# GpSimd's quantisation in quarters and its subln product in halves, in an attention and ternary feed-forward kernel

## The diff under test

The three passes of a weight are made over four pieces of 512 columns in turn, and `w_ready` counts pieces. The product is made over two halves of 512 columns, each once its half of the activation is there, and `actg_done` counts halves. All values are the same.

```diff
+PIECES = 4
...
                 if b == 0:
-                    pe.wait_ge(w_ready, 2)
+                    pe.wait_ge(w_ready, 2 * PIECES)
...
-                    pe.wait_ge(w_ready, 3)
+                    pe.wait_ge(w_ready, 3 * PIECES)
...
                 if b >= 2:
-                    dve.wait_ge(actg_done, b - 1)
+                    dve.wait_ge(actg_done, 2 * (b - 1))
...
             def gained_max(b):
-                dve.wait_ge(actg_done, b + 1)
+                dve.wait_ge(actg_done, 2 * (b + 1))
...
             def ternary(w):
-                a = w_raw[:, w, :]
+
                 pool.wait_ge(w_scale_done, w + 1)
-                pool.tensor_scalar(a, a, w_scale[:, w:w + 1], ROUND, ALU.mult, ALU.add).then_inc(w_rounded, 1)
-                pool.wait_ge(w_rounded, w + 1)
-                pool.tensor_scalar(a, a, ROUND + 1.0, ROUND - 1.0, ALU.min, ALU.max).then_inc(w_clamped, 1)
-                pool.wait_ge(w_clamped, w + 1)
-                pool.tensor_scalar(w_int[:, w, :], a, -ROUND, 1.0, ALU.add, ALU.mult).then_inc(w_ready, 1)
+                for c in range(PIECES):
+                    at = slice(c * WCOLS // PIECES, (c + 1) * WCOLS // PIECES)
+                    a = w_raw[:, w, at]
+                    pool.tensor_scalar(a, a, w_scale[:, w:w + 1], ROUND, ALU.mult, ALU.add).then_inc(w_rounded, 1)
+                    pool.wait_ge(w_rounded, PIECES * w + c + 1)
+                    pool.tensor_scalar(a, a, ROUND + 1.0, ROUND - 1.0, ALU.min, ALU.max).then_inc(w_clamped, 1)
+                    pool.wait_ge(w_clamped, PIECES * w + c + 1)
+                    pool.tensor_scalar(w_int[:, w, at], a, -ROUND, 1.0, ALU.add, ALU.mult).then_inc(w_ready, 1)
...
-            def gain_act(b):
-                pool.wait_ge(act_done, 2 * b + 2)
-                if b >= 2:
+            def gain_act(b, c):
+                pool.wait_ge(act_done, 2 * b + c + 1)
+                if c == 0 and b >= 2:
                     pool.wait_ge(y_round_done, b - 1)
-                pool.tensor_tensor(acts_g[b % 2][:, :], act[b % 2][:, :, :].rearrange("p c i -> p (c i)"), gain[:, :], ALU.mult
-                                   ).then_inc(actg_done, 1)
+                half = slice(c * HALF, (c + 1) * HALF)
+                pool.tensor_tensor(acts_g[b % 2][:, half], act[b % 2][:, c, :], gain[:, half], ALU.mult).then_inc(actg_done, 1)
...
                     cube(r)
-                    gain_act(r)
+                    gain_act(r, 0)
+                    gain_act(r, 1)
```

## The computation

```python
def activation_quant(x):
    scale = 127.0 / jnp.clip(jnp.max(jnp.abs(x), axis=-1, keepdims=True), EPS, None)
    return jnp.clip(jnp.round(x * scale), -128.0, 127.0) / scale

def weight_quant(w):                       # to -1, 0, 1 times the mean
    scale = 1.0 / jnp.clip(jnp.mean(jnp.abs(w)), EPS, None)
    return jnp.clip(jnp.round(w * scale), -1.0, 1.0) / scale

def subln(x, g):
    var = jnp.mean(jnp.square(x), axis=-1, keepdims=True)
    return x * jax.lax.rsqrt(var + LN_EPS) * g
...
gate = bit_linear(x, w_gate)               # both operands quantised
up = bit_linear(x, w_up)
activated = up * jnp.square(jax.nn.relu(gate))
activated = subln(activated, subln_weight)
return bit_linear(activated, w_down)
```

## The kernel as it stood

| | |
|---|---|
| median of three runs | 171.01 us |
| the profiled execution | 169.57 us, span 167.8 us |
| mean granted TensorE clock in it | 0.928 |
| busy: PE, DVE, ACT, POOL | 122.0, 107.5, 103.2, 63.1 us |
| weight passes on POOL (one of the three lines) | x3, 1972 ns each |
| subln products on POOL | x8, 2350 ns each |
| maxima of the product on DVE | x8, 1208 ns each |
| roundings of x on DVE | x8, 1349 ns each |

### Profiler output for the unedited kernel

One profiled execution on the slowest core, in us unless ns is written; L12 is line 12 of the kernel. 1 busy time (PEld: TensorE's weight loads), 2 busy tenths in 40 slices (PEclk: granted clock), 3 DMA queues, 4 the chain that ended last, 5 costly groups with the idle time before them and its releaser, 6 DMA issues.

```text
span 167.8 us, 2843 instructions
## 1 busy us (share of the span) xinstructions
PE 122.0 (73%) x886; PEld 67.4 (40%) x886; DVE 107.5 (64%) x225; ACT 103.2 (62%) x205; POOL 63.1 (38%) x106
## 2 busy tenths in 40 slices
PE   0360976989979699879699999974476658664373
PEld 0130524647436346455354644432152343342241
DVE  0150787666655756636858691339996998997641
ACT  3130043667798358787456878778929877877520
POOL 2873079200000660000950000109875667667800
PEclk9999999999999969999879999999969987999755
DMA  4987773274765614622602201200000000010000
GB/s 131 312 274 216 242 225 92 68 217 148 234 192 172 205 57 133 213 84 95 207 3 95 98 6 23 103 0 2 0 6 31 0 31 31 0 37 31 33 31 31
DMA packets 16223, 17.24 MB, mean 103 GB/s; under 512 B 1344, under 2 KB 12112, under 8 KB 16208
## 3 DMA queue, kind: packets, MB, share of 16 engines
q1 hardware_dynamic: 16208, 17.06, 32.9%
HBM read 12.26 MB, written 4.73 MB: 101 GB/s over the span
## 4 chain that ended last, share of the span: by engine, by line
PE 42%; issue 14%; DMA 13%; DVE 13%; ACT 7%; POOL 6%; SPq 3%; DVEq 0%; ACTq 0%
PE psum L356 8%; PE psum L368 8%; PE psum L343 8%; POOL acts_g L880 6%; PE psum L512 4%; DMA image<-zt 4%; DMA w_raw<-wd_t 3%; PE psum L324 3%; PE psum L327 3%; DMA w_raw<-wu_t 2%; DVE neg_max L666 2%; DVE y_int_t L781 2%; DMA wq<-wq_t 2%; DMA stack<-image 2%; SPq L239 2%
## 5 line engine op out<-in xcount | busy, mean ns | idle before, releaser
L666 DVE TENSOR_REDUCE neg_max<-psum 128x2 f32<-128x512 f32 x64 | 42.7, 687 | 26.5 <-PE psum L343 26.2
L541 ACT ACTIVATE probs<-psum 128x512 f32<-128x512 f32 x64 | 37.4, 595 | 15.6 <-PE psum L356 15.1
L343 PE MATMUL psum<-stack 96*128 96x256 bf16 x128 | 28.0, 311 | 5.0 <-DMA stack<-image 3.9
L356 PE MATMUL psum<-stack 99*128 99x256 bf16 x128 | 26.5, 294 | 3.3 <-ACT probs L541 2.8
L880 POOL TENSOR_TENSOR acts_g<-act,gain 128x1024 f32<-128x1024 f32 x8 | 18.8, 2350 | 12.7 <-issue 5.8
L829 POOL TENSOR_SCALAR w_raw<-w_raw,w_scale 128x2048 f32<-128x2048 f32 x3 | 5.9, 1972 | 43.4 <-DVE w_scale L700 43.4
L368 PE MATMUL psum<-probs,v_sb 128*32 128x256 f32 x256 | 21.1, 406 | 0.0
L490 PE MATMUL psum<-w_int,x_int_t 128*128 128x512 bf16 x64 | 16.7, 407 | 0.9 <-ACT x_int_t L618 0.9
L885 POOL TENSOR_TENSOR tok<-tok 128x1 f32<-128x1 f32 x40 | 8.0, 199 | 24.7 <-DMA gain<-subln 20.9
L343 PEld LDWEIGHTS psum<-stack 96*128 96x128 bf16 x128 | 13.4, 109 | 9.6 <-DMA stack<-image 5.2
L512 PE MATMUL psum<-w_int,y_int_t 128*128 128x256 bf16 x64 | 11.6, 342 | 7.5 <-DVE y_int_t L781 7.5
(11 more groups left out here) (71 smaller groups left out, 182.9 us busy)
## 6 DMA issues: line engine op xcount, KB each, us to landing
stack<-image SPq DMA_DIRECT2D x32, 192.0 KB, 2.9
image<-zt SPq DMA_DIRECT2D x16, 128.0 KB, 2.7
image<-zt SPq DMA_DIRECT2D x8, 192.0 KB, 2.9
w_raw<-wg_t SPq DMA_DIRECT2D x2, 512.0 KB, 5.2
w_raw<-wu_t SPq DMA_DIRECT2D x2, 512.0 KB, 5.3
w_raw<-wd_t SPq DMA_DIRECT2D x2, 512.0 KB, 5.2
out<-out_sb SPq DMA_DIRECT2D x8, 128.0 KB, 1.7
x_all<-x SPq DMA_DIRECT2D x1, 768.0 KB, 7.8
```

Of the source, the lines that this page charges most:

```text
L343: mm = pe.matmul(SC[h % 2][:, q * T:(q + 1) * T], two[0:KZ, STAT, h % HH, q * P:(q + 1) * P], two[0:KZ, MOV, h % HH, :], start=True, stop= ...
L356: mm = pe.matmul(LG[h % 2][:, k * T:(k + 1) * T], two[0:KL, STAT, h % HH, k * P:(k + 1) * P], two[0:KL, MOV, h % HH, :], start=True, stop= ...
L541: act_e.activation(probs[:, h, :, :].rearrange("p k q -> p (k q)"), LG[h % 2], ACT.Exp, scale=SCALE).then_inc(probs_done, 1)
L666: dve.tensor_reduce(neg_max[:, h, :], SC[h % 2].rearrange("p (q k) -> p q k", q=TT), AX_X, ALU.max, negate=True).then_inc(max_done, 1)
```

## Expected

From the feed-forward rounds on, VectorE was taken as all but full, with GpSimd setting one of its steps. Eight rounds summed to 3.5 us gained, the quartered quantisation counted 0, giving 167.5 us, range 165.3 to 170.0.

## Measured

The edit saved 5.4% of the run time.

The kernel after takes 161.99 us (median of four runs, 160.69 to 165.1); the kernel before, with one more run, 170.96 us. The ratio is 0.9462, with a 95% interval of 0.9369 to 0.9554: 5.4% faster, where 2% was forecast. The profiled execution took 162.69 us, with a span of 160.8 us and a mean granted clock of 0.933.

What follows compares the result with a forecast made beforehand.

Steps and rivals of the forecast that it cites:

- the mechanism in the feed-forward rounds: GpSimd's whole product holds VectorE's rounding of the next tile (1.76 us); starting the first half early ends the rounding 1.1 us earlier.
- The step that failed is the one on the weights: Quantisation in quarters: 27 more instructions near 0.2 us each, counted as 0 because GpSimd waits 20.9 us for the subln weight.
- The term of the rounds: Eight feed-forward rounds, about 0.3 us in the first and last and where clock or matmuls decide, summed to 3.5 us.
- The forecast chain: In a round: half a product costs some 1.27 us, second half ends near 145.15, rounding near 145.3, 1.1 us earlier.
- the 0.7 us that the prediction gave as the most: In a round: ScalarE's square ends at 148.25, so the activation starting at 149.01 can move 0.7 us at most.
- The rival that did not come: In the rounds: first half holds VectorE's copy of y, losing the 1.1 us; about 172 us; slower by over 1% 0.05.

## Looking back

### Why the prediction was wrong

The forecast was 167.5 us (165.3 to 170.0); it is 161.99. The direction was right, and so was the mechanism in the feed-forward rounds. The step that failed is the one on the weights.

**The main cause, and the term that was missed.** The larger part of the gain, some 5 us, comes from the weights in quarters: shorter GpSimd passes hold up VectorE, and with it TensorE, for less time. The prediction set the quartered quantisation at 0 us, because GpSimd waits for the subln weight behind it (20.9 us). That it has slack is right (15.5 us after), but GpSimd's own time was not the price. While a whole pass of 1.97 us over the third weight ran, VectorE's cast of 8 columns of row maxima took 1.49 us, up to the pass's end, and TensorE stood 1.67 us for it; behind that its granted clock fell to 0.56. In quarters the cast takes 0.21 us, the clock stays at 1.00 there, and the next cast comes after 3.63 us, not 6.47. With the weights in quarters and the product whole, the kernel took 164.54 us where before took 170.4 us on the same chip; the faster two of its four runs (162.84, 163.03) lie some 5 us under the faster six of the thirteen of before (167.18 to 168.96). Its attention steps ended 6.7 us earlier than those of before (94.4 in place of 101.1 us), and each weight has its part in that: 1.3 us at the first, where VectorE's subtraction of the maxima had been held for 1.92 us, and 2.84 us at each of the others. Of the 2.84 us, 1.27 us are the hold and 1.57 us the lower clock: in two executions with whole passes the clock stayed up behind the same hold, and the next cast came after 4.90 and 4.91 us.

The sign stood in the profile of before (line, operation, tile, count: shortest/median/longest ns, first and last start):

```profile
L679 DVE CAST max_part<-neg_max x16: 184/185/1487, 19.9 to 99.9; 128x8 bf16<-128x8 f32 x16
L683 DVE TENSOR_TENSOR max_part<-neg_max,max_part x16: 194/196/1920, 20.2 to 100.1; 128x8 bf16<-128x8 f32 x16
```

The prediction had seen the rounding held by the product, and did not ask which other VectorE operations run beside a long GpSimd one. The Trainium skill, "SBUF — State Buffer", section "Who interferes with whom", says that VectorE and GpSimd share a pair of SBUF ports, held for a whole instruction; that VectorE's copies, casts and tensor-scalar operations can meet it, and a tensor-tensor operation with both inputs in SBUF; and that a reduction never does. The traces agree: the cast (1.49 us), the subtraction (1.92 us) and the rounding (1.76 us) were held, and a reduction of 256 columns in SBUF that started 0.40 us into a product took 0.41 us, as it does elsewhere. Not every tensor-scalar operation was held: those on a single column took 0.15 to 0.22 us inside the products, as elsewhere.

**The term of the rounds.** It was set at 3.5 us and measured 4.0 us (66.7 to 62.7 us from the first rounding of x to the end). A part of that is the granted clock, 0.87 before and 0.91 after in these stretches: a kernel with the product whole and only the third weight in quarters took 65.8 us at 0.92, which leaves 3.1 us. So the closeness to 3.5 us owes something to chance. The forecast chain held: half a product took 1.27 us, as estimated, the rounding ends 0.16 us after the second half, and at a clock of 1.00 a round takes 5.37 us in place of 5.94, a gain of 0.57 us of the 0.7 us that the prediction gave as the most. The missing part is VectorE's copy of y, which waits 0.46 us for TensorE's transposes and still runs when ScalarE's square ends; so the second activation starts 0.18 us behind the square (137.76 to 137.94), and not right at its end. ScalarE then waits 0.62 us for that activation, so the round goes through several engines, and none of them sets it alone. With the product in halves that both wait for the whole activation a round took 5.72 us, so the shorter operation alone gives 0.22 us of a round and the early start 0.35. In the total this term is less sure than in the trace: the kernel with the product in halves and the weights whole took 169.0 us, a ratio of 0.9921 (0.982 to 1.0022).

**The rival that did not come.** The prediction feared that the first half would hold the copy of y, at 172 us. The copy took 0.69 us wholly beside it. The Trainium skill, "VectorE: DVE Perf Modes", section "Why PSUM operands drop a tier", says that a PSUM operand keeps an operation out of the mode that needs both SBUF read ports; the copy reads PSUM, and the trace agrees.

**What adds up, and what does not.** In the traces of before and after 3.0 us lie in the attention steps and 4.0 us in the rounds, 7.0 us of span; the medians are 9.0 us apart. Most of the 2 us between them is the choice of executions: the profiled one of before (169.57 us) was 1.4 us faster than its median, that of after (162.69 us) 0.7 us slower. The 3.0 us also show too little of what the quarters give. In after the clock fell to 0.50 at 36.9 and at 71.0 us, where the execution with the quarters alone kept 1.00; between the same casts around these falls after took 11.52 and 14.63 us, the other 9.30 and 12.33, so the falls cost 4.5 us. In front of the second of them TensorE had stood 2.12 us for ScalarE, which had first waited 0.91 us for the down weight to arrive; with the quarters alone it was 1.38 and 0.18 us. What made the first of them, and how often after meets such falls, is open.

### What to carry to other kernels

Look in the profile for operations whose longest case is many times their shortest (here 1487 and 184 ns for the cast, 1771 and 353 ns for the rounding), and for the engine whose operation ends just before theirs: that gives the price of a long instruction on an engine that is idle for more than half of the span. A long GpSimd instruction is worth cutting, even where GpSimd has slack, when another engine waits for VectorE work beside it: here the hold lasted to the end of the one instruction that ran, with passes of 2048, 1024 and 512 columns alike (casts of 1.49, 0.64 and 0.21 us). Then follow the hold to TensorE: the pause that it made cost as much again in the granted clock (1.57 us behind a hold of 1.27 us).

### What was not expected of the hardware

A hold of 1.28 us on an 8-column cast cost 2.84 us, more than twice its length. The larger part was the granted clock, 0.56 and 0.59 over 4 us after TensorE had stood for 1.67 us. Such a fall did not always come: in five traces with whole passes, seven of the nine casts of the second and third weight that a whole pass held were followed by one before the next cast, and two were not. In the four traces with pieces, none of the seven shorter pauses at these casts (0.39 and 0.82 us) was. VectorE gets in between two GpSimd instructions, even where the next one follows at once: before, the subtraction took its normal 0.20 us from 81.72, behind a pass that ended at 81.64 and 0.01 us ahead of the next, which began at 81.73.
